# The piecewise linear layer's result: its rounding moved from VectorE to GpSimd, two tiles behind the step between the knots

## The chip, the cores and the metric

The kernel runs on one core of a Trainium2 chip, in one launch. The metric is the device time of that launch in microseconds, as the median of several runs. The core has five engines, each of which works through its own queue of instructions in order: TensorE (PE in the profile, its weight loads PEld), VectorE (DVE), ScalarE (ACT), GpSimd (POOL), and SyncE (SP), which issues DMAs here. They wait for each other through counting semaphores only.

## What is computed

The reference is a transformer trunk of four layers on 16 batches of 128 tokens of width 128: cross-attention and a feed-forward part in each, some of them with experts. The change lies in the feed-forward part of layer 1, which rounds to multiples of 2^-8 and takes a piecewise linear GELU between 33 knots, 0.25 apart:

```python
def pwlin_gelu_basic(x, mantissa_bits_in, mantissa_bits_out):
    xq = float2fix(x, mantissa_bits_in)
    y = jnp.interp(xq, _PWL_X, _PWL_Y)
    y = jnp.where(xq > 4.0, xq, jnp.where(xq < -4.0, jnp.float32(0.0), y))
    return float2fix(y, mantissa_bits_out)
h = jnp.einsum('bsd,df->bsf', x, w1) + b1
h = float2fix(h, MANT_BITS)
h = pwlin_gelu_basic(h, MANT_BITS, MANT_BITS)
h = float2fix(h, MANT_BITS)
out = jnp.einsum('bsf,fd->bsd', h, w2) + b2
return float2fix(out, MANT_BITS)
```

## The kernel before, in words

Eleven stages follow one another; each engine has one function per kind of stage, and a stage begins when all engines have ended the one ahead. The stage here is L1f (`feed_forward` with `N.pwl` set). Its 2048 tokens are four groups g of 512 columns (`NG` = 4), its 512 hidden units four chunks c of 128 partitions (`FC` = 4). So there are 16 hidden tiles of 128x512 f32, numbered n = 4g + c.

A tile goes through these instructions. TensorE makes its bank in PSUM out of three bf16 products (L691). VectorE adds the bias and rounds (L2308, `rounded_hidden`), finds the knot below (L2315) and how far the value lies above it (L2317, both in `knots_of`). ScalarE evaluates GELU at the knot and at the next one (L1725 and L1726). GpSimd takes the difference of the two, the step (L2818). Two tiles later in its own order VectorE multiplies distance and step (L2326) and adds the lower value (L2330, both in `interpolate`), and rounds the result in place in `N.HF` (L2335, `round_result`) by adding and subtracting the constant `ROUND8`. In VectorE's queue the order within tile n is: L2308 of n, L2326 and L2330 of n-2, L2315 and L2317 of n, L2335 of n-2. Tiles 14 and 15 are finished at the stage's end by `finish`.

Once a group's four tiles are rounded (`K.rounded` at 4(g+1)), TensorE contracts it with the f32 second weight (`contract`, also L691, matmuls of f32): 4 x 4 products and the bias, y of group g. TensorE's order is: chunks 0 and 1 of group g, the turned tokens of group g+1, chunks 2 and 3 of group g, then the contract of group g-1. VectorE rounds y (L2384) and adds it to the tokens (L2386): groups 0 and 1 within tiles 8 and 12, behind L2335; group 2 behind tile 15, ahead of the last two interpolations; group 3 at the end.

GpSimd's order is, for each group: rstd of a later group (L2656 or L2653, then L2658), the four steps, a later rstd pair, and the low half of the stage's weights for the next one (`split_weights`, L2663; two of them in group 3). Then, for the next stage, it shifts prepared tokens (L2672), on whose result VectorE's next statistics (L1889) wait.

Of the kernel before, what the change touches and what calls it, by code (L numbers as in the profile page):

```python
# [7 lines left out]
ALU = mybir.AluOpType  # L8
# [8 lines left out]
FC = F // 128  # L17
GB = 4
NG = B // GB
# [3 lines left out]
ROUND8 = 1.5 * 2.0 ** 15  # L23
# [66 lines left out]
def group(g):  # L90
    return slice(GB * g, GB * g + GB)
# [1767 lines left out]
def vector_program(K, dve):  # L1859

    sem = Waiter(dve)
    hi, norms, stats, affines, stages = Tally(), Tally(), Tally(), Tally(), Tally()
    recips, ones_set, chain, scaled = Tally(), Tally(), Tally(), Tally()
    hidden_split, knots, rounded, base_added = Tally(), Tally(), Tally(), Tally()
    chosen_set, indexed, experts_w, experts_b = Tally(), Tally(), Tally(), Tally()
    tiles, own_added, gate_diffs = Tally(), Tally(), Tally()
    routed_norm, second_norm, prepared_norm = {}, {}, {}
# [29 lines left out]
    def shift_of(g, number):  # L1897

        sem.wait_ge(K.rstd_ready, number)
        dve.scalar_tensor_tensor(K.shift[:, group(g)], K.moments[:, group(g), 0], -1.0, K.rstd[:, group(g)], ALU.mult,  # L1900
                                 ALU.mult).then_inc(K.shift_ready, 1)
# [28 lines left out]
    def layer_tokens(N, g):  # L1930

        xs, key = g % 2, (N.name, "x", g)
        if N.gain is None:
            split_lo(K.xT_lo[:, xs], bank_of(key), K.xT_hi[:, xs], key)
        else:
            sem.wait_ge(K.hi_copied, hi.n + 1)
            hi.one()
            dve.tensor_tensor(K.xT_lo[:, xs], K.xT[:, xs], K.xT_hi[:, xs],
                              ALU.subtract).then_inc(K.affine_split, affines.one())
# [351 lines left out]
    def feed_forward(N):  # L2291
        name = N.name
        number, unfinished = {}, []
# [10 lines left out]
        def rounded_hidden(g, c):  # L2304

            n, key = FC * g + c, (name, "h", g, c)
            sem.wait_ge(K.filled, K.fill[key])
            empty(dve.tensor_scalar(N.PW[n % 4][0], bank_of(key), K.col(N.b1, c), ROUND8, ALU.add, ALU.add), key)  # L2308

        def knots_of(g, c):  # L2310

            n = FC * g + c
            r1, knot, _, _ = N.PW[n % 4]
            sem.wait_ge(*K.emptied_at((name, "h", g, c)))
            dve.tensor_scalar(knot, r1, ROUND8 + 0.125, ROUND2, ALU.subtract, ALU.add).then_inc(K.knots, knots.one())  # L2315
            sem.wait_ge(K.knots, knots.n)
            dve.scalar_tensor_tensor(N.above[n % 2], knot, ROUND8 - ROUND2, r1, ALU.add, ALU.subtract).then_inc(K.above_knot, 1)  # L2317

        def interpolate(g, c):
            n = FC * g + c  # L2320
            _, _, y0, step = N.PW[n % 4]
            above = N.above[n % 2]
            y = N.HF[g % 2][:, c, :]
            sem.wait_ge(K.steps_ready, n + 1)
            sem.wait_ge(K.above_knot, n + 1)
            dve.scalar_tensor_tensor(above, above, -4.0, step, ALU.mult, ALU.mult).then_inc(K.stepped, 1)  # L2326
            if g >= 2:
                sem.wait_ge(K.filled, K.fill[name, "y", g - 2])
            sem.wait_ge(K.stepped, n + 1)
            dve.tensor_tensor(y, above, y0, ALU.add).then_inc(K.interpolated, 1)  # L2330

        def round_result(g, c):
            y = N.HF[g % 2][:, c, :]
            sem.wait_ge(K.interpolated, FC * g + c + 1)
            dve.tensor_scalar(y, y, ROUND8, ROUND8, ALU.add, ALU.subtract).then_inc(K.rounded, rounded.one())  # L2335

        def finish(up_to):

            while unfinished and unfinished[0][0] <= up_to:
                tile = unfinished.pop(0)  # L2340
                interpolate(*tile)
                round_result(*tile)

        def hidden(g):
            u = g % 2
            for c in range(FC):
                if N.pwl:
                    rounded_hidden(g, c)
                    late = unfinished.pop(0) if len(unfinished) == 2 else None
                    if late is not None:  # L2350
                        interpolate(*late)
                    knots_of(g, c)
                    if late is not None:
                        round_result(*late)
                    unfinished.append((g, c))
                    if c == 0 and g >= 2:
                        contract(g - 2)
                    if c == 1 and g + 1 < NG:
                        layer_tokens(N, g + 1)
                    if c == 1 and g + 2 < NG:  # L2360
                        shift_of(g + 2, number[g + 2])
                    continue
                sem.wait_ge(*K.emptied_at((name, "h", g, c)))
                dve.tensor_tensor(N.HL[u][:, c, :], N.HF[u][:, c, :], N.HH[u][:, c, :],
                                  ALU.subtract).then_inc(K.hidden_split, hidden_split.one())
# [9 lines left out]
        def contract(g):  # L2375
            key = (name, "y", g)
            acc, bank = N.accumulate[:, group(g), :], bank_of(key)
            v = bank.rearrange("p (b d) -> p b d", b=GB)
            sem.wait_ge(K.filled, K.fill[key])
            if N.pwl:  # L2380
                if g >= 1:
                    sem.wait_ge(K.routed, number["acc", g - 1])
                r = K.xT[:, 0].rearrange("p (b d) -> p b d", b=GB)
                empty(dve.tensor_scalar(r, v, ROUND8, ROUND8, ALU.add, ALU.subtract), key)  # L2384
                sem.wait_ge(*K.emptied_at(key))
                dve.tensor_tensor(acc, acc, r, ALU.add).then_inc(K.routed, chain.one())  # L2386
                number["acc", g] = chain.n
                return
            if N.add_source:
                sem.wait_ge(K.base_added, number["added", g])  # L2390
            empty(dve.tensor_tensor(acc, acc, v, ALU.add), key)
# [243 lines left out]
def gpsimd_program(K, pool):  # L2635

    sem = Waiter(pool)
    norms, stages, masks, shifted, steps = Tally(), Tally(), Tally(), Tally(), Tally()

    def begin():  # L2640
        sem.wait_ge(K.stage_done, 4 * stages.n)
# [18 lines left out]
    def split_weights(n):  # L2660
        high, low = K.halves_of(n)
        sem.wait_ge(K.w_copied, n + 1)
        pool.tensor_tensor(low, K.stage[:, n % 2, 0:K.chunks[n][2]], high, ALU.subtract).then_inc(K.w_split, 1)  # L2663

    def prepare(A, step, g):
        N = A.prepare
        if step == 0:
            rstd(slice(0, 128), group(g), N.twice)
        if step == 2:
            v = N.group(g)  # L2670
            sem.wait_ge(K.scaled, NG * N.number + g + 1)
            pool.tensor_tensor(v, v, N.shift, ALU.add).then_inc(K.shifted, shifted.one())  # L2672
# [133 lines left out]
    def feed_forward(N):  # L2806
        begin()
        if N.then is not None:
            prepare_sort(N.then)
        for g in range(NG + 1):  # L2810
            if g < NG:
                if g + 2 < NG:
                    rstd(slice(0, 128), group(g + 2))
                for c in range(FC if N.pwl else 0):
                    n = FC * g + c
                    _, _, y0, step = N.PW[n % 4]
                    sem.wait_ge(K.interpolands, n + 1)
                    pool.tensor_tensor(step, step, y0, ALU.subtract).then_inc(K.steps_ready, steps.one())  # L2818
            if N.then is not None and g == 2:
                for r in (0, 1):  # L2820
                    rstd(slice(0, 128), group(r))
            if g in (NG - 2, NG - 1) and N.next is not None:
                prepare(N.next, 0, g - NG + 2)
            for n in K.loads_of(N.name, g):
                split_weights(n)
        if N.next is not None:
            prepare(N.next, 2, 0)
            rstd(slice(0, 128), group(0))
            prepare(N.next, 2, 1)
        if N.then is not None:  # L2830
            for r in (2, 3):
                rstd(slice(0, 128), group(r))
            scatter(N.then, 0, range(HB))
        end()

    def prepare_sort(R):
        pool.memset(R.every, 1.0).then_inc(K.every_set, 1)
        sem.wait_ge(K.every_set, R.number + 1)
        pool.affine_select(out=R.earlier, in_=R.every, pattern=[[1, S]], compare_op=ALU.is_gt, fill=0.0, base=0,
                           channel_multiplier=-1)  # L2840
        pool.iota(R.tile_no_u[0:1, :], pattern=[[1, R.NT]], base=0, channel_multiplier=0)
        for v in R.sums[0] + R.sums[1]:
            ins = pool.memset(v[:, 0:4], 0.0)
        ins.then_inc(K.sort_ready, 1)
# [380 lines left out]
```

## Time and profile before

| | |
|---|---|
| median of 3 runs | 1275.94 us (1274.2 to 1277.41) |
| the profiled execution | 1281.78 us, span 1280.0 us |
| PE, PEld | 977.3 us (76%), 721.6 us (56%) |
| DVE, ACT, POOL | 844.2 us (66%), 723.7 us (57%), 550.2 us (43%) |
| the stage L1f | from about 442.5 to about 526.9 us of the span |

Busy times are of the whole span; they average over stages with different limits. Times below are in us from the start of the span; a line such as L2335 is the line of the kernel before. "area" is the large carved area in SBUF, in which most tiles of this stage lie.

### The profile page before, as it was taken

To read this page: it belongs to the slowest core of one execution; us is meant where nothing else is said; L and a number is where in the kernel's file an instruction comes from. 1 tells how busy PE (TensorE), PEld (TensorE's weight loads), DVE (VectorE), ACT (ScalarE), POOL (GpSimd) and SP (SyncE) were. 2 spreads that over 40 slices of the span, in tenths; PEclk is the share of its full clock that TensorE was granted. 3 is DMA by queue.
4 is the path that set the end of the run, shared out by engine and by line. 5 is a ranking of instruction groups with operands and counts; after the bars stand their busy time and mean duration, and the time that the engine had idled before them with its cause. 6 is when DMAs were issued, how large, how long until landed. Compare 5 with 4: busy or idle time off the path is not lost.

```text
span 1280.0 us, 38470 instructions
## 1 busy us (share of the span) xinstructions
PE 977.3 (76%) x15452; PEld 721.6 (56%) x15452; DVE 844.2 (66%) x2286; ACT 723.7 (57%) x1479; POOL 550.2 (43%) x575
## 2 busy tenths in 40 slices
PE   3788767979999755588987589978299966885874
PEld 2456556746767634345664356766187843554763
DVE  4666645787888699678875567766454558675532
ACT  5776454676665543466646567666265575763321
POOL 2565714355436344354352322132541475566132
PEclk9788678999999967689998879999699977876787
DMA  3321232210010000110001000000231221110122
GB/s 102 91 82 43 60 83 71 66 43 27 27 27 27 31 21 8 38 39 12 3 4 43 1 2 4 5 3 1 78 109 31 63 68 41 42 39 27 51 75 77
DMA packets 59723, 53.28 MB, mean 42 GB/s; under 512 B 10590, under 2 KB 47966, under 8 KB 59358
## 3 DMA queue, kind: packets, MB, share of 16 engines
q1 hardware_dynamic: 53777, 41.62, 11.3%
q0 software_dynamic: 4096, 8.40, 2.2%
q8 instruction: 129, 2.11, 0.7%
q10 hardware_dynamic: 1679, 0.81, 0.2%
q14 instruction: 42, 0.34, 0.1%
HBM read 33.90 MB, written 16.25 MB: 39 GB/s over the span
## 4 chain that ended last, share of the span: by engine, by line
PE 44%; DVE 26%; ACT 11%; issue 9%; POOL 6%; DMA 3%; POOLq 1%; ACTq 0%; DVEq 0%; SPq 0%
PE psum L691 16%; PE psum L1237 6%; PE psum L1255 5%; DVE area L1908 4%; POOL sorted_in L2853 3%; PE psum L814 3%; DVE stats L1889 2%; PE psum L698 1%; ACT xn L1348 1%; DVE negm L2044 1%; ACT area L1324 1%; DVE area L2076 1%; DVE area L2179 1%; PE psum L1214 1%; PE psum L863 1%
## 5 line engine op out<-in xcount | busy, mean ns | idle before, releaser
L1324 ACT ACTIVATE area<-psum 128x512 bf16<-128x512 f32 (+4 forms) x214 | 106.9, 525 | 115.2 <-PE psum L691 54.7
L1908 DVE TENSOR_TENSOR area<-psum,area 128x512 bf16<-128x512 f32 (+4 forms) x206 | 117.0, 601 | 38.5 <-ACT area L1324 37.1
L2563 DVE TENSOR_TENSOR area<-area 128x512 bf16<-128x512 f32 x106 | 73.1, 691 | 96.3 <-ACT area L1806 68.5
L1237 PE MATMUL psum<-xT_hi,moe 128*128 128x128 bf16 x848 | 110.3, 229 | 8.9 <-DVE xT_lo L1908 4.5
L1503 ACT ACTIVATE area<-psum 77x1024 f32<-77x1024 f32 (+1 forms) x96 | 92.7, 1016 | 27.3 <-PE psum L814 27.3
L2044 DVE TENSOR_REDUCE negm<-psum 128x4 bf16<-128x308 f32 (+1 forms) x192 | 95.6, 540 | 15.4 <-PE psum L784 15.4
L1255 PE MATMUL psum<-moe,area 128*128 x1272 | 104.9, 223 | 0.9 <-DVE area L2572 0.9
L2663 POOL TENSOR_TENSOR moe<-stage,moe 128x512 bf16<-128x512 f32 x47 | 54.8, 1166 | 117.9 <-ACT moe L1319 117.9
L1237 PEld LDWEIGHTS psum<-xT_hi,moe 128*128 x848 | 81.8, 102 | 20.8 <-issue 11.6
L1237 PE MATMUL psum<-xT_lo,moe 128*128 128x128 bf16 x424 | 93.2, 229 | 0.0
L1255 PEld LDWEIGHTS psum<-moe,area 128*128 128x128 bf16 x1272 | 84.6, 100 | 12.6 <-issue 1.4
L2656 POOL TENSOR_SCALAR rstd<-moments 128x4 f32<-128x4 f32 (+1 forms) x49 | 13.5, 276 | 168.6 <-DVE moments L1893 168.5
L2783 POOL TENSOR_TENSOR area<-area 128x640 bf16<-128x640 f32 x64 | 79.1, 1258 | 0.5 <-ACT area L1659 0.5
L691 PE MATMUL psum<-w_a,area 128*128 128x128 bf16 x880 | 62.8, 224 | 20.6 <-DVE area L1908 13.7
L1806 ACT ACTIVATE area<-psum,L2be 128x128 f32<-128x128 f32 x184 | 52.4, 368 | 42.0 <-PE psum L1237 41.6
L2724 POOL TENSOR_TENSOR area<-area 128x512 bf16<-128x512 f32 x32 | 33.2, 1039 | 90.5 <-DVE area L2063 80.7
L2688 POOL DMA_INDIRECT area<-sorted_out,row_index x32 | 34.3, 1071 | 84.9 <-DMA sorted_out<-area 76.0
L2706 POOL TENSOR_TENSOR area<-area 77x1024 bf16<-77x1024 f32 x32 | 59.9, 1890 | 24.7 <-ACT area L1503 24.7
L691 PEld LDWEIGHTS psum<-w_a,area 128*128 128x128 bf16 x880 | 52.2, 100 | 30.3 <-issue 19.0
L1908 DVE TENSOR_TENSOR xT_lo<-psum,xT_hi 128x512 bf16<-128x512 f32 (+1 forms) x44 | 29.4, 668 | 57.6 <-ACT xT_hi L1324 57.6
L2218 DVE TENSOR_REDUCE area<-psum 128x4 bf16<-128x320 f32 x128 | 55.7, 480 | 8.0 <-PE psum L1009 8.0
L2853 POOL DMA_INDIRECT sorted_in<-w_b,row_index x32 | 33.9, 1058 | 62.8 <-DVE row_index L2525 54.5
(258 smaller groups left out, 2938.3 us busy)
## 6 DMA issues: line engine op xcount, KB each, us to landing
area<-sorted_in SPq DMA_DIRECT2D x22, 256.0 KB, 3.7
sorted_out<-area SPq DMA_DIRECT2D x22, 256.0 KB, 2.5
stage<-in_w_L0m SPq DMA_DIRECT2D x16, 256.0 KB, 2.9
stage<-in_w_L2m SPq DMA_DIRECT2D x16, 256.0 KB, 2.7
stage<-in_w_L3m SPq DMA_DIRECT2D x16, 256.0 KB, 2.8
sorted_in<-area SPq DMA_DIRECT2D x2, 1472.0 KB, 7.3
stage<-in_w_L2a SPq DMA_DIRECT2D x8, 320.0 KB, 3.3
stage<-in_w_L1x SPq DMA_DIRECT2D x6, 320.0 KB, 3.1
```

Source lines behind the costliest of these rows:

```text
L691: ins = pe.matmul(out, lhsT, rhs, start=i == 0, stop=i == len(terms) - 1)
L1237: ins = pe.matmul(bank[:, S * c:S * c + S], lhsT, v, start=n == 0, stop=n == 2)
L1255: ins = pe.matmul(out, v, rhs, start=R.b2 is None and term == 0 and c == 0, stop=term == 2 and c == FC - 1)
L1324: ins = act.activation(out, bank, ACT.Copy)
L1503: act.activation(A.PF[n % 4][0:A.L, :].rearrange("p (k n) -> p k n", k=2), K.ST[0:A.L, 2 * half:2 * half + 2, :], ACT.Exp, scale=A.scale). ...
L1908: ins = dve.tensor_tensor(out, bank, high, ALU.subtract)
L2044: empty(dve.tensor_reduce(K.negm[:, s, 4 * k:4 * k + 4], bank_of(key)[:, 0:4 * L].rearrange("p (h l) -> p h l", h=4), AX.X, ALU.max, negat ...
L2218: empty(dve.tensor_reduce(A.NM[b % 2][:, 96 + 4 * t:100 + 4 * t], bank_of(key)[:, 0:4 * CP].rearrange("p (h l) -> p h l", h=4), AX.X, ALU.max,
L2563: dve.tensor_tensor(R.HL[u], R.HF[u], upper(R.HF[u]), ALU.subtract).then_inc(K.tile_split, tiles.one())
L2706: pool.tensor_tensor(A.PL[n % 4][0:A.L], A.PF[n % 4][0:A.L, :].rearrange("p (h q) -> p h q", h=8), A.PH[n % 4][0:A.L], ALU.subtract).then_ ...
L2783: pool.tensor_tensor(A.PL[n % 4], A.PF[n % 4], A.PH[n % 4], ALU.subtract).then_inc(K.p_split, 1)
L2853: pool.indirect_dma_start(R.rows_in[half], bass.IndirectOffsetOnAxis(ap=K.row_index[:, c, HB * half + b:HB * half + b + 1], axis=0), R.nor ...
```

## The change

The rounding of the result leaves VectorE. GpSimd does the same operation, with the same constants, on the same tile in place. It stands in GpSimd's queue behind the step of the tile two later: after the step of tile n comes the rounding of tile n-2, and it waits for the interpolation of that tile (`K.interpolated`). The roundings of tiles 14 and 15 stand behind the weight splits of group 3, ahead of those listed for g = 4 and ahead of L2672. TensorE's wait on `K.rounded` is as it was, and counts GpSimd's instructions.

```diff
         def finish(up_to):
             while unfinished and unfinished[0][0] <= up_to:
-                tile = unfinished.pop(0)
-                interpolate(*tile)
-                round_result(*tile)
+                interpolate(*unfinished.pop(0))
...
                     knots_of(g, c)
-                    if late is not None:
-                        round_result(*late)
                     unfinished.append((g, c))
...
+        def round_result(n):
+            y = N.HF[n // FC % 2][:, n % FC, :]
+            sem.wait_ge(K.interpolated, n + 1)
+            pool.tensor_scalar(y, y, ROUND8, ROUND8, ALU.add, ALU.subtract).then_inc(K.rounded, 1)
...
                     sem.wait_ge(K.interpolands, n + 1)
                     pool.tensor_tensor(step, step, y0, ALU.subtract).then_inc(K.steps_ready, steps.one())
+                    if n >= 2:
+                        round_result(n - 2)
...
                 prepare(N.next, 0, g - NG + 2)
+            if N.pwl and g == NG:
+                for n in range(FC * NG - 2, FC * NG):
+                    round_result(n)
             for n in K.loads_of(N.name, g):
```

## Rows read from the trace of the kernel before

**Rows 1.** Busy time of each engine in the stage's stretch, instructions, granted clock, DMA.

```profile
443.68:516.58 72.90, 38.04 (x165) 24.72 (x162) 70.63 (x137) 30.44 (x52) 34.51 (x30) 0.68 0.08 25
```

**Rows 2.** Waits from 443 to 528: us in total, times, longest.

```profile
PE psum L691 <- DVE area L2335: 17.9, 4, 7.2
```

**Rows 3.** The four contracts: length, busy PE, PEld, DVE, ACT, POOL, granted clock.

```profile
464.38:472.06 7.68, 7.67 (x37) 6.62 (x37) 7.54 (x13) 3.43 (x8) 2.54 (x2) 0.61 0.01 2
482.78:489.28 6.50, 6.50 (x37) 5.60 (x37) 6.37 (x12) 1.79 (x4) 2.54 (x2) 0.74 0.00 0
501.46:509.38 7.92, 7.92 (x36) 6.67 (x36) 7.73 (x21) 3.81 (x8) 3.44 (x3) 0.59 0.00 0
516.58:525.40 8.82, 8.81 (x36) 7.47 (x36) 1.94 (x11) 4.47 (x9) 2.53 (x3) 0.52 0.09 33
```

**Rows 4.** VectorE in order: start, duration, engine, line, operation, output and input, idle before.

```profile
472.92 0.75 DVE L2308 TENSOR_SCALAR area<-psum,cols 128x512 f32<-128x512 f32 x1 [0.22 <-PE psum L691]
474.91 1.07 DVE L2315 TENSOR_SCALAR area<-area 128x512 f32<-128x512 f32 x1
...
491.12 0.72 DVE L2308 TENSOR_SCALAR area<-psum,cols 128x512 f32<-128x512 f32 x1
...
510.58 0.68 DVE L2384 TENSOR_SCALAR xT<-psum 128x512 f32<-128x512 f32 x1
...
513.36 1.28 DVE L2335 TENSOR_SCALAR area<-area 128x512 f32<-128x512 f32 x1
...
516.00 0.43 DVE L2335 TENSOR_SCALAR area<-area 128x512 f32<-128x512 f32 x1
```

**Rows 5.** VectorE in order, from L2315 of tile 4 to L2315 of tile 5.

```profile
459.37 0.42 DVE L2315 TENSOR_SCALAR area<-area 128x512 f32<-128x512 f32 x1
...
460.43 0.42 DVE L2335 TENSOR_SCALAR area<-area 128x512 f32<-128x512 f32 x1
460.77 0.74 DVE L2308 TENSOR_SCALAR area<-psum,cols 128x512 f32<-128x512 f32 x1
...
462.76 0.42 DVE L2315 TENSOR_SCALAR area<-area 128x512 f32<-128x512 f32 x1
```

**Rows 6.** GpSimd's instructions by line and shape: count, busy us, mean ns, idle before.

```profile
L2715 POOL TENSOR_SCALAR_AFFINE_SELECT area<-area 128x1024 f32<-128x1024 f32 x32 | 34.5, 1097 | 16.1 <-ACT area L1503 16.1
...
L2818 POOL TENSOR_TENSOR area<-area 128x512 f32<-128x512 f32 x16 | 20.6, 1289 | 36.8 <-ACT area L1726 36.8
...
L2839 POOL TENSOR_SCALAR_AFFINE_SELECT area<-area 128x128 bf16<-128x128 bf16 x3 | 1.2, 393 | 0.2
```

**Rows 7.** GpSimd in order: a weight split, and the steps of tiles 4, 9 and 13.

```profile
457.90 1.40 POOL L2663 TENSOR_TENSOR w_a<-stage,w_a 128x640 bf16<-128x640 f32 x1
...
461.23 1.26 POOL L2818 TENSOR_TENSOR area<-area 128x512 f32<-128x512 f32 x1 [0.34 <-ACT area L1726]
...
483.02 1.27 POOL L2818 TENSOR_TENSOR area<-area 128x512 f32<-128x512 f32 x1 [4.32 <-ACT area L1726]
...
501.70 1.27 POOL L2818 TENSOR_TENSOR area<-area 128x512 f32<-128x512 f32 x1 [4.32 <-ACT area L1726]
```

**Rows 8.** All engines in order: the step of tile 0 and L2317 of tile 1.

```profile
446.30 1.53 POOL L2818 TENSOR_TENSOR area<-area 128x512 f32<-128x512 f32 x1 [1.03 <-ACT area L1726]
...
446.74 1.65 DVE L2317 SCALAR_TENSOR_TENSOR psum<-area 128x512 f32<-128x512 f32 x1
```

**Rows 9.** All engines in order, tile 12: a weight split, L2315, L2386.

```profile
492.99 1.39 POOL L2663 TENSOR_TENSOR w_a<-stage,w_a 128x640 bf16<-128x640 f32 x1
493.09 1.58 DVE L2315 TENSOR_SCALAR area<-area 128x512 f32<-128x512 f32 x1
...
496.36 1.56 DVE L2386 TENSOR_TENSOR x<-x,xT 128x512 f32<-128x512 f32 x1
```

**Rows 10.** All engines in order, behind the stage's last contract.

```profile
523.28 1.27 POOL L2672 TENSOR_TENSOR area<-area,wide 128x512 f32<-128x512 f32 x1 [4.22 <-DVE area L1923]
...
526.15 0.69 DVE L2386 TENSOR_TENSOR x<-x,xT 128x512 f32<-128x512 f32 x1
```

More of the change, by code:

```diff
@@ L1863, in vector_program @@
     recips, ones_set, chain, scaled = Tally(), Tally(), Tally(), Tally()
-    hidden_split, knots, rounded, base_added = Tally(), Tally(), Tally(), Tally()
+    hidden_split, knots, base_added = Tally(), Tally(), Tally()
     chosen_set, indexed, experts_w, experts_b = Tally(), Tally(), Tally(), Tally()
@@ L2330, in interpolate @@
             dve.tensor_tensor(y, above, y0, ALU.add).then_inc(K.interpolated, 1)
[L2332 to L2335, printed above, removed]
         def finish(up_to):
             while unfinished and unfinished[0][0] <= up_to:
-                tile = unfinished.pop(0)
-                interpolate(*tile)
-                round_result(*tile)
+                interpolate(*unfinished.pop(0))
         def hidden(g):
```

## The prediction, made before the change was run

> **What bounds the kernel now.** The change touches one of the eleven stages, the feed-forward stage L1f, so I read that stage alone: first the busy times of its stretch, then the four stretches in which TensorE runs a second product, then single instructions of VectorE and GpSimd. From 443.68 to 516.58 VectorE is busy 70.63 of 72.90 us while TensorE, ScalarE and GpSimd are busy 38, 30 and 35 us [rows 1]; the reader should see that VectorE's queue has no gaps here. But there is a second limit. The four contracts wait 17.9 us for VectorE's rounding [rows 2], then run 6.5 to 8.8 us each [rows 3], and in-order TensorE gives VectorE's next group only behind them. At tile 8 VectorE was already waiting for it, 0.22 us before L2308 [rows 4]. I call these places joints: round of tile 3 to contract 0 to L2308 of tile 8; round of 7 to contract 1 to L2308 of tile 12; round of 11 to contract 2 to L2384 of y2; round of 15 to contract 3 to the stage's end.
>
> **What is removed.** Sixteen L2335 on VectorE. One takes 0.42 us, but the next instruction starts 0.34 us after it (460.43 to 460.77) [rows 5]; 0.33 is used below. Tile 14's took 1.28 us because GpSimd held something that it needed [rows 4]. So VectorE loses 15 x 0.33 + 1.2 = 6.1 us of work, and that is the most that the edit could gain if VectorE alone set the pace.
>
> **What is added, and its price.** Sixteen GpSimd tensor_scalars of 128x512 f32, one input, in place. The trace of before has none of that size. From above: L2818, the same shape with two inputs, 1.29 us on average (1.27 for most). From below: half of the one-input L2715 of 128x1024 f32, 1.097 us, gives 0.55. The nearest rows are the one-input L2715 and L2839 (393 ns at 128 elements): 704 ns for 896 more elements, 0.786 ns each, so 393 + 384 x 0.786 = 0.69 us [rows 6]. I take 0.70; that L2839 is bf16 and that the function differs makes it an estimate, with 0.55 and 1.27 as ends. The Trainium skill's page "GPSIMD Engine Reference" (Engine selection) states that GpSimd's one-input work goes at about line rate; at its 1.2 GHz that would be an estimate of 0.43 us, and the sum below would come out at about -0.6 us in place of +0.9.
>
> **What is moved.** The round of tile n-2 stands on GpSimd behind the step (L2818) of tile n. So TensorE's release for contract 0 no longer comes from VectorE's queue in tile 5 but from GpSimd behind step 5; likewise steps 9 and 13 for contracts 1 and 2. The step starts 1.86 us after its tile's L2315 (459.37 to 461.23) [rows 5, 7], since two ScalarE instructions lie between. Queued behind a round on GpSimd are the next step, the weight split L2663 and the rstd pair of each group; round 15 stands ahead of L2672. No DMA is moved.
>
> **Shared access.** VectorE's L2317 took 1.65 us where it met a step on GpSimd [rows 8]; L2315 took 1.58 us in place of 0.42 beside an L2663, and L2386 took 1.56 us behind a step where another took 0.69 [rows 5, 9, 10]: 1.16 us lost, and 0.87. VectorE begins when GpSimd's instruction ends (494.38, L2315 done at 494.67). L2308, L2326 and L2330 read PSUM and show no such stretch. All rows of this kind have GpSimd working on two inputs; whether a one-input round holds VectorE off too has no row. Bounds: nothing, or its whole length; I take the whole length, as every GpSimd row here that VectorE met did so. In the sum below the former would be 0.6 us less. The Trainium skill's page "SBUF — State Buffer" (Who interferes with whom) says that GpSimd and a VectorE instruction in a two-port mode or with two SBUF inputs exclude each other for a whole instruction, which speaks against this change and for the upper bound.
>
> **The sum, joint by joint** (new time against the trace's).
>
> Joint 0. Three L2335 ahead of L2315 of tile 5 are gone: -1.0. But round 1 pushes L2663, which now ends at 459.30, 0.07 ahead of L2315 of tile 4 [rows 5, 7]. Step 3 comes 0.3 earlier, the round adds 0.75 with its hand-over, so L2663 ends at about 459.7 while VectorE would like to start L2315 at 458.7: it begins in effect at 459.6, +0.2. From there to L2315 of tile 5 it was 3.39 us, now 3.06; step 4 (1.27 us) ends 0.07 after VectorE wants to start, so L2315 of tile 5 is at 462.72, as good as unchanged (462.76). Step 5 ends at 462.72 + 1.86 + 1.27 = 465.85, round 3 at 466.6, and contract 0 starts 0.15 later at 466.75, against 464.38 [rows 3]: +2.4. So L2308 of tile 8 moves from 472.92 to 475.3 and VectorE idles there.
>
> Tile 8 to 9. One L2335 less (0.33). L2315 of tile 8, 1.07 us now [rows 4], no longer meets L2663, which does not move with the joint: 0.65. L2384 comes 0.33 earlier, so L2386 starts ahead of step 8 and not behind it: 0.87, with a margin of some 0.1 us. The lag falls to 2.4 - 1.85 = +0.55.
>
> Joint 1. Step 9 ends at 484.29 + 0.55 [rows 7], round 7 at 485.6, contract 1 starts at 485.75 against 482.78: +3.0. It takes 6.50 us, and the first hidden bank another 0.86 (contract 0 ended at 472.06, L2308 came at 472.92): L2308 of tile 12 at 493.1 against 491.12 [rows 4], +2.0. VectorE alone would have been there at about 491.1.
>
> Tile 12 to 13. -0.33, -0.87 as before, and of the 1.16 us that L2315 loses to L2663 [rows 9] about 0.2 stays, as L2663 comes later too: -0.96. Lag 2.0 - 2.16 = -0.15.
>
> Joint 2. Step 13 ends at 502.97 - 0.15, L2315 of tile 14 goes first (0.33), round 11 ends at 503.85, contract 2 starts at 504.0 against 501.46 and ends after 7.92 us at 511.9; L2384 moves from 510.58 to 511.95, +1.35.
>
> Joint 3. From L2384 to L2335 of tile 15 it is 5.42 us now (510.58 to 516.00) [rows 4]. Tile 14's L2335 goes (-1.2); L2386 may wait for L2663, 0 to 0.87, taken as 0.4. So round 15 starts at 516.55 and ends at 517.3, and contract 3 starts at 517.45 against 516.58 [rows 3]: **+0.9 us**. Behind it nothing gets later: L2672 now follows round 15 and puts the chain of L1889, rstd and normalisation about 2.5 us later, so the last L2672 ends at 524.55 + 2.5 = 527.05, while L2386 of the last group ends at 526.84 + 0.9 [rows 10]. That cover is 0.7 us thick; if it is gone, the excess is the cost.
>
> The profiled execution took 1281.78 us (span 1280.0 and 1.78 around it); the median of the runs is 1275.94, 0.5% less. The stage is the same work in both, so I carry the difference over: 1275.94 + 0.9 = 1276.8.
>
> **What the unknowns do.** The round's length enters joint 0 twice (L2663 and round 3), then once at each further joint, and about half a time at tile 12: 5.5 us per us. At 0.55 the sum is +0.1; at 0.9 it is +2.0. With the port and L2386 terms the forecast's own range is -1 to +2.5 us.
>
> **Rivals.**
> (a) The round costs GpSimd what a two-input instruction costs, 1.27 us. For it: most GpSimd rows of this size are that long; against it: L2715. Then 5.5 x 0.57 = 3.1 more, and as a step and a round fill 2.6 us of a 3.06 us tile, L2663 and rstd push the next steps as well; up to ten times 0.57 = 5.7. Slower by +4.0 to +6.6, 1281 in the middle; it decides from about 1.1 us per round. The Trainium skill's "GPSIMD Engine Reference" (its opening) calls GpSimd the wrong choice for plain elementwise work, VectorE being about twice as fast; by that the round would stand near this end.
> (b) Contracts get a lower clock. The granted clock was 0.52 to 0.74 in the four [rows 3]: mostly the 1.2 GHz level, in parts 2.4. TensorE idled 17.9 us ahead of them and idles about as long after the change. Were all as slow as contract 3, the first three would take 1.1, 2.3 and 0.9 more: +4.3, 1281.
> (c) They get a higher clock. Length times clock is 4.6 (8.82 x 0.52) to 4.8 us; at the full clock contract 3 alone gives 4.1 us, and the joints shrink until VectorE's own pace, at most 6.1 us shorter, is the limit. 1271. No contract before had it.
> (d) The round does not hold off VectorE: 0.6 less, 1276.2.
>
> **Chances.** Forecast 0.65, (a) 0.17, (b) 0.08, (c) 0.07, (d) 0.03. A measurement of this kernel tells about 0.3% (3.8 us) from no change. Faster by more: (c) and a little of the forecast, 0.09. Slower: (a) and most of (b), 0.23. Within: 0.68. The range, 1273.0 to 1281.0, takes in the forecast with (d) and the nearer half of (a) and (b).
>
> **What would show it.** Right: contracts 0 to 2 start at or behind the end of a GpSimd round, some 2 to 3 us later than now against their step; VectorE shows idle time, released by TensorE, ahead of L2308 of tiles 8 and 12 (2 to 3 us each) and ahead of L2384 of y2; the two 1.56 us L2386 fall to 0.7; a round takes 0.55 to 0.9 us. Wrong: rounds over 1.1 us; VectorE without gaps at those places; contracts of about 5 us.

## The result, and the profile after

| | before | changed |
|---|---|---|
| median | 1279.83 us (1274.20 to 1284.91, 11 runs) | 1293.51 us (1286.67 to 1299.64, 11 runs) |
| ratio | | 1.0095, 95% interval 1.0067 to 1.0122 |
| profiled execution | 1281.78 us, span 1280.0 | 1284.94 us, span 1283.2 |

The change makes the kernel slower by 0.95%, 9 to 16 us. The forecast was +0.9 us, in a range of -3 to +5 us about the kernel before, with 0.68 on "no change"; the time lies above the range's upper end. The kernel before came out at 1279.83 us in eleven runs, 3.9 us above the three from which the forecast started, so differences are compared here and not times. The profiled execution of the changed kernel is shorter than any of its timed runs, and outside the stage the two traces differ by 5 us. So the stage is compared by a clock of its own below, which runs from the start of the first L2308 to the end of the last addition of y.

Behind `round_result` the lines of the changed kernel have moved: the step is L2815 there (L2818 before), the weight split L2654 (L2663), the shift of prepared tokens L2663 (L2672), the rounding and addition of y L2375 and L2377 (L2384 and L2386). L2805 is the round itself, on GpSimd.

The round, by its line in the changed kernel (count: shortest, median, longest in ns; then who waited for it, in us, and how many times):

```profile
L2805 POOL TENSOR_SCALAR area<-area x16: 1917/1948/2427, 453.4 to 521.1; 128x512 f32<-128x512 f32 x16
...
who waited for it (us, times):
  PE psum L691: 31.3, 4
```

It takes 1.92 us at its shortest and 2.05 on average (32.7 us in 16), where 0.70 was assumed. It is longer than the two-input step beside it (1.27), which was the upper bound. TensorE waits 31.3 us for it, against 17.9 for VectorE's L2335 [rows 2].

Busy times of the changed kernel's stage up to contract 3 (length; PE, PEld, DVE, ACT, POOL; granted clock, DMA):

```profile
442.39:523.14 80.75, 36.30 (x165) 24.55 (x163) 63.57 (x119) 30.43 (x52) 64.89 (x45) 0.71 0.07 23
```

VectorE was busy for 70.63 of 72.90 us [rows 1] and is now for 63.57 of 80.75: its busy time fell by 7 us, and its idle time grew from 2.3 to 17.2 us. GpSimd went from 34.51 to 64.89 us. The rows below are in VectorE's order (start, duration, line, idle before and its releaser). Four of them have the gaps, and the last two show what followed in the stage's tail:

```profile
476.43 0.75 DVE L2308 TENSOR_SCALAR area<-psum,cols 128x512 f32<-128x512 f32 x1 [5.06 <-PE psum L691]
...
497.61 0.75 DVE L2308 TENSOR_SCALAR area<-psum,cols 128x512 f32<-128x512 f32 x1 [5.46 <-PE psum L691]
...
516.33 0.69 DVE L2375 TENSOR_SCALAR xT<-psum 128x512 f32<-128x512 f32 x1 [1.90 <-PE psum L691]
...
525.37 0.87 DVE L1889 BATCH_NORM_STATS2 stats<-area 128x6 f32<-128x128 f32 x4 [4.95 <-POOL area L2663]
...
531.54 0.69 DVE L1923 TENSOR_TENSOR area<-area,wide 128x512 f32<-128x512 f32 x1 [3.18 <-ACT area L1357]
532.15 0.68 DVE L2375 TENSOR_SCALAR xT<-psum 128x512 f32<-128x512 f32 x1
```

The first three are the joints of tiles 8 and 12 and of y2, at the places that were forecast; only the first of them had an idle time before, of 0.22 us [rows 4]. The fourth is in the stage's tail. The next rows show how the first joint comes late: GpSimd from the step of tile 4 to the round of tile 3, and then TensorE's contract 0:

```profile
461.52 1.51 POOL L2815 TENSOR_TENSOR area<-area 128x512 f32<-128x512 f32 x1
463.11 1.93 POOL L2805 TENSOR_SCALAR area<-area 128x512 f32<-128x512 f32 x1
465.01 1.49 POOL L2815 TENSOR_TENSOR area<-area 128x512 f32<-128x512 f32 x1
466.47 2.36 POOL L2805 TENSOR_SCALAR area<-area 128x512 f32<-128x512 f32 x1
...
468.97 2.05 PE L691 MATMUL psum<-area 128*128 128x128 f32 x8 [10.99 <-POOL area L2805]
```

No idle time stands between GpSimd's instructions here. A step and a round fill 3.2 us or more, while VectorE's tile is down from 3.39 to 3.05 us: GpSimd has become the engine that sets the pace ahead of the joints, and contract 0 starts 26.58 us behind the first L2308, where it started 20.70 behind it.

### The profile page after: what moved, and what is told of

Read it like the earlier page. It is cut to its first block, busy times and chain, and to the rows that moved or that the text cites. A ratio compares the mean times of both kernels' runs of the same rounds, so it can differ in the third digit from the quotient of the medians.

```text
span 1283.2 us, 38470 instructions
## 1 busy us (share of the span) xinstructions
PE 966.7 (75%) x15452; PEld 714.1 (56%) x15452; DVE 839.3 (65%) x2270; ACT 723.7 (56%) x1479; POOL 582.8 (45%) x591
## 4 chain that ended last, share of the span: by engine, by line
PE 42%; DVE 25%; ACT 12%; issue 9%; POOL 8%; DMA 4%; POOLq 1%; ACTq 0%; DVEq 0%; SPq 0%
PE psum L691 16%; PE psum L1237 6%; PE psum L1255 5%; DVE area L1908 4%; POOL sorted_in L2855 2%; PE psum L814 2%; DVE stats L1889 2%; ACT xn L1348 2%; DVE negm L2044 2%; ACT area L1324 1%; PE psum L698 1%; DVE area L2179 1%; POOL area L2805 1%; DVE area L2076 1%; DVE area L2218 1%
## 5 line engine op out<-in xcount | busy, mean ns | idle before, releaser
L2654 POOL TENSOR_TENSOR moe<-stage,moe 128x512 bf16<-128x512 f32 x47 | 54.9, 1169 | 116.9 <-ACT moe L1319 116.9
L1503 ACT ACTIVATE area<-psum 77x1024 f32<-77x1024 f32 (+1 forms) x96 | 92.7, 1017 | 26.0 <-PE psum L814 26.0
L2679 POOL DMA_INDIRECT area<-sorted_out,row_index x32 | 33.9, 1060 | 85.8 <-DMA sorted_out<-area 77.0
L2649 POOL TENSOR_TENSOR rstd<-rstd,cols 128x4 f32<-128x4 f32 (+1 forms) x53 | 58.1, 1096 | 4.4
```

The source lines that it names most:

```text
L1503: act.activation(A.PF[n % 4][0:A.L, :].rearrange("p (k n) -> p k n", k=2), K.ST[0:A.L, 2 * half:2 * half + 2, :], ACT.Exp, scale=A.scale). ...
L2649: pool.tensor_tensor(r, r, K.col("half", 0, n)[parts, :], ALU.pow).then_inc(K.rstd_ready, 1)
```

## The experiments

The experiments were to tell three theories apart. Price: the round takes long, and its time lies on the way to the contracts. Place: whatever stands behind the step of two tiles later comes too late, at any price. Occupancy: GpSimd's added work holds VectorE off, as its steps and weight splits did in the kernel before [rows 8, 9]. The table has the start of contracts 0 to 3 and the end of the stage, in us from the first L2308, and the ratio of times to the kernel before. The kernel with the single prices, which only serves for the length of instructions, is not in it.

| kernel | one round on GpSimd, median us | contracts 0, 1, 2, 3 start | stage ends | time ratio (95%) |
|---|---|---|---|---|
| before | (VectorE) | 20.70, 39.10, 57.78, 72.90 | 83.16 | 1 |
| before, second trace | (VectorE) | 20.71, 39.58, 58.26, 73.37 | 81.89 | |
| changed | 1.95 | 26.58, 45.59, 66.99, 80.75 | 91.73 | 1.0095 (1.0067 to 1.0122) |
| changed, second trace | 1.95 | 26.57, 46.68, 67.15, 82.66 | 93.64 | 1.0091 (1.0064 to 1.0118) |
| half the columns | 1.07 | 23.66, 43.07, 61.52, 74.82 | 85.80 | 1.0049 (1.0018 to 1.0081) |
| cheap form, unrounded | 0.62 | 22.77, 40.42, 59.57, 71.47 | 82.45 | 0.9999 (0.9984 to 1.0014) |
| two cheap instructions | 0.62 + 0.64 | 24.19, 45.32, 66.60, 79.07 | 90.07 | 1.0077 (1.0052 to 1.0102) |
| round ahead of the step | 2.03 | 23.10, 39.59, 57.59, 72.68 | 83.67 | 1.0029 (1.0006 to 1.0052) |
| one wait more, rounds on VectorE | (VectorE) | 22.34, 41.88, 60.58, 74.21 | 83.27 | 1.0002 (0.9973 to 1.0031) |
| extra GpSimd work, rounds on VectorE | (1.93, spare) | 23.05, 40.74, 59.04, 75.68 | 85.82 | 1.0014 (0.9987 to 1.0042) |
| last tiles on VectorE | 11 rounds of 2.08 (mean) | 21.49, 38.16, 55.46, 70.52 | 79.55 | 0.9995 (0.9975 to 1.0014) |
| the same with two cheap instructions | 11 x (0.73 + 0.91) (means) | 22.55, 39.91, 58.60, 74.58 | 83.98 | 1.0032 (1.0014 to 1.0051) |

A contract takes 5.0 to 8.9 us in these traces; in the kernel before the shortest had a granted clock of 0.74 and the longest 0.52 [rows 3]. So a single stage end is uncertain by a few us. The start of contract 0 has no contract ahead of it and is steadier: 20.70 and 20.71 in the two traces of the kernel before, 26.58 and 26.57 in those of the changed one.

**Half the columns.**

```diff
-            pool.tensor_scalar(y, y, ROUND8, ROUND8, ALU.add, ALU.subtract).then_inc(K.rounded, 1)
+            pool.tensor_scalar(y[:, 0:256], y[:, 0:256], ROUND8, ROUND8, ALU.add, ALU.subtract).then_inc(K.rounded, 1)
```

> The round on GpSimd works on the first 256 columns of each tile only; the other 256 stay unrounded. Place in the queue, waits and count are those of the changed kernel. Price theory (the 1.92 us of a round stand on the way to the contracts): a round falls to about 1.0 us, and at 5.5 us of time per us of round the kernel gets about 5 us faster than the changed one, some 3 us over the kernel before. Place theory (whatever stands behind the step comes too late): little changes, 9 us or more over the kernel before. Occupancy theory (VectorE is held off by GpSimd): VectorE's waits halve, 5 us over.

```profile
L2805 POOL TENSOR_SCALAR area<-area x16: 1062/1072/1293, 453.5 to 516.1; 128x256 f32<-128x256 f32 x16
```

The row is its round's, by line as above: 1.07 us, 0.88 less than the changed kernel's. The stage falls from 91.7 and 93.6 to 85.8 us and the time from +0.95% to +0.49%: 6 us less than the changed kernel, where the price theory had 5. What stays, 6.3 us over the kernel before (2.3 to 10.4), is more than that theory's 3, near the 5 of the occupancy theory and, by its upper end, not clear of the place theory's 9. So this run alone does not decide between the three.

**Round ahead of the step.**

```diff
                 for c in range(FC if N.pwl else 0):
                     n = FC * g + c
                     _, _, y0, step = N.PW[n % 4]
+                    if n >= 2:
+                        round_result(n - 2)
                     sem.wait_ge(K.interpolands, n + 1)
                     pool.tensor_tensor(step, step, y0, ALU.subtract).then_inc(K.steps_ready, steps.one())
-                    if n >= 2:
-                        round_result(n - 2)
```

> On GpSimd the round of tile n-2 stands ahead of the step of tile n and not behind it; nothing else differs from the changed kernel. The round can start when L2330 is done, 0.1 us behind the start of L2315, and ends 2.0 us behind it, where the changed kernel ends it 5.05 us behind it (1.86 + 1.27 + 1.92). Price theory and place theory: three contracts start 3 us earlier, the kernel is within 3 us of the one before. Occupancy theory: GpSimd's work is the same, so about 12 us over the kernel before stay.

Contracts start 3.5, 6.0, 9.4 and 8.1 us earlier than in the changed kernel, and the time is 0.29% over the kernel before (0.06 to 0.52). GpSimd does the same work at the same price and is busy for 64.6 of 72.7 us up to contract 3, yet at most 6.7 of the 9 to 16 us are left. So occupancy in itself is not the loss; what counts is what of the price lies between the last interpolation of a group and its contract.

**One wait more**, in the kernel before.

```diff
                 sem.wait_ge(K.rounded, FC * (g + 1))
+                if g + 1 < NG:
+                    sem.wait_ge(K.steps_ready, FC * (g + 1) + 2)
```

> The kernel before, rounding on VectorE, with one wait more: TensorE starts the contracts of groups 0 to 2 only when the step of the tile two behind the group's last is done on GpSimd. Place theory: this is all of the change's lateness that does not hang on the price; contracts start about 1.7 us later at three joints, of which one has 1 us of slack: 3 to 5 us over the kernel before, or more if the place alone explains the loss. Price theory: 1.5 to 4 us, and the rest of the 12 us comes from the round's 1.92 us. Occupancy theory: no change.

Contracts 0 to 3 start 1.6, 2.8, 2.8 and 1.3 us later than in the first trace of before, yet the time does not move (1.0002). All theories but occupancy had expected 1.5 us or more, so the result as it stands is the one that occupancy named; the interval allows up to 4 us. The lateness that the place brings without the round's price is thus at most 4 of the 9 to 16 us.

**Extra work on GpSimd**, in the kernel before.

```diff
                     pool.tensor_tensor(step, step, y0, ALU.subtract).then_inc(K.steps_ready, steps.one())
+                    if n >= 2:
+                        sem.wait_ge(K.spare_done, n - 1)
+                        pool.tensor_scalar(spare, spare, ROUND8, ROUND8, ALU.add, ALU.subtract).then_inc(K.spare_done, 1)
```

> The kernel before, rounding on VectorE, with a GpSimd tensor_scalar of the same form on a spare tile behind each step (14 of them); nobody waits for them. Occupancy theory: GpSimd is as full as in the changed kernel and holds off VectorE as often; at least half of the 12 us appear. Price and place theory: GpSimd's 3.2 us per tile fit into VectorE's 3.39, so 0 to 3 us, out of weight splits and rstd that come later.

The time ratio is 1.0014 (0.9987 to 1.0042), and contract 3 starts 2.8 us later than in the first trace of before. GpSimd is nearly as full as in the changed kernel, busy for 62.7 of the 75.7 us up to contract 3. The interval's upper end is 5.4 us, less than the half of the loss that the occupancy theory had named as its least. So occupancy explains less than half, and possibly nothing.

**Single prices**, in the kernel before.

```diff
                     pool.tensor_tensor(step, step, y0, ALU.subtract).then_inc(K.steps_ready, steps.one())
+                    sem.wait_ge(K.spare_done, n + 1)
+                    form = n // 2 if n < 12 else None
+                    if form == 0:
+                        ins = pool.tensor_scalar(spare, spare, ROUND8, ROUND8, ALU.add, ALU.subtract)
+                    elif form == 1:
+                        ins = pool.tensor_scalar(spare, spare, ROUND8, None, ALU.add)
+                    elif form == 2:
+                        ins = pool.tensor_tensor(spare, spare, spare, ALU.subtract)
+                    elif form == 3:
+                        ins = pool.tensor_copy(spare, spare)
+                    elif form == 4:
+                        ins = pool.tensor_scalar(spare[:, 0:256], spare[:, 0:256], ROUND8, ROUND8, ALU.add, ALU.subtract)
+                    else:
+                        ins = pool.tensor_scalar(spare, spare, 2.0, 1.0, ALU.mult, ALU.add)
+                    ins.then_inc(K.spare_done, 1)
```

> The kernel before with one GpSimd instruction more behind each step, on a spare tile of 128x512 f32 for which nobody waits, two tiles each of: tensor_scalar with two operations, tensor_scalar with one, tensor_tensor, tensor_copy, tensor_scalar on 256 columns, and from tile 10 on tensor_scalar with multiply and add. It asks what makes a round cost 1.92 us. If each operation costs: one operation takes about 1.1 us and the copy 0.7. If it is the form: one operation takes 1.9 as well, and the copy or the two-input tensor_tensor (1.27) less. 256 columns: 1.07, as in the run with half the width.

GpSimd in order in this kernel (start, duration): L2826 adds and subtracts, L2828 only adds, L2830 is the two-input form with the spare tile as both inputs, L2834 has 256 columns, L2836 multiplies and adds.

```profile
455.16 2.13 POOL L2826 TENSOR_SCALAR area<-area 128x512 f32<-128x512 f32 x1
...
462.07 1.49 POOL L2828 TENSOR_SCALAR area<-area 128x512 f32<-128x512 f32 x1
...
468.02 1.03 POOL L2830 TENSOR_TENSOR area<-area 128x512 f32<-128x512 f32 x1
...
491.14 1.07 POOL L2834 TENSOR_SCALAR area<-area 128x256 f32<-128x256 f32 x1
...
495.19 0.62 POOL L2836 TENSOR_SCALAR area<-area 128x512 f32<-128x512 f32 x1
```

Neither expectation fits: it is not the count of operations (one add 1.49, multiply and add together 0.62) and not the instruction as such. The price of a GpSimd tensor_scalar depends on which operations it is given, by a factor of three at one shape (0.62 to 1.92). Every short tensor_scalar of these runs multiplies first and adds second; a multiply alone, or an add ahead of a multiply, was not run. The copy, in the list by shape (count, busy us, mean ns, idle before), is as short as multiply and add:

```profile
L2832 POOL COPY area<-area 128x512 f32<-128x512 f32 x2 | 1.2, 606 | 0.0
```

**The cheap form in the round's place.**

```diff
-            pool.tensor_scalar(y, y, ROUND8, ROUND8, ALU.add, ALU.subtract).then_inc(K.rounded, 1)
+            pool.tensor_scalar(y, y, 1.0, 0.0, ALU.mult, ALU.add).then_inc(K.rounded, 1)
```

> The changed kernel, with the round's place, waits and count, but GpSimd multiplies by 1 and adds 0 in place of adding and subtracting the constant, so the result stays unrounded; the run with single prices showed 0.62 us for this form on 128x512 against 1.92. It puts the price near the 0.70 us that the prediction took, and so tests the rest of its sum. Price theory: contracts 0 to 3 start 2.2, 2.8, 2.4 and 0.5 us later than in the kernel before, counted from the stage's first L2308, and the time is 0.5 us over the kernel before (the sum at 0.62 us per round), within 0.3% in any case. Place theory: most of the 0.9% stays.

```profile
L2805 POOL TENSOR_SCALAR area<-area x16: 612/618/842, 453.4 to 513.1; 128x512 f32<-128x512 f32 x16
...
472.57 0.75 DVE L2308 TENSOR_SCALAR area<-psum,cols 128x512 f32<-128x512 f32 x1 [1.72 <-PE psum L691]
...
491.49 0.75 DVE L2308 TENSOR_SCALAR area<-psum,cols 128x512 f32<-128x512 f32 x1 [3.22 <-PE psum L691]
...
516.08 0.87 DVE L1889 BATCH_NORM_STATS2 stats<-area 128x6 f32<-128x128 f32 x4 [3.07 <-POOL area L2663]
```

The rows are the round's, and VectorE's gaps at tiles 8 and 12 and in the tail. This is the change at the price that the prediction took, within 0.1 us. The time ratio is 0.9999 (0.9984 to 1.0014) against the sum's +0.04%. Contracts start 2.1, 1.3, 1.8 and -1.4 us later than in before's first trace, where 2.2, 2.8, 2.4 and 0.5 were expected. Joint 0 is as worked out. The later ones are up to 1.9 us earlier, in a trace whose first three contracts took 0.8 us less than before's in sum; the tail, from contract 3 to the end, is 0.7 us longer (10.98 us against 10.26) although contract 3 took 1.1 us less. So the sum's agreement with the time is in part luck: terms that it missed go opposite ways. But the place and the count of instructions are the changed kernel's, and the loss is gone: it hangs on the price.

**Two cheap instructions for the round.**

```diff
-            pool.tensor_scalar(y, y, ROUND8, ROUND8, ALU.add, ALU.subtract).then_inc(K.rounded, 1)
+            pool.tensor_scalar(y, y, 1.0, ROUND8, ALU.mult, ALU.add).then_inc(K.raised, 1)
+            raised.one()
+            sem.wait_ge(K.raised, raised.n)
+            pool.tensor_scalar(y, y, 1.0, -ROUND8, ALU.mult, ALU.add).then_inc(K.rounded, 1)
```

> The changed kernel, with each round on GpSimd as two instructions, multiply by 1 and add the constant, multiply by 1 and subtract it; the result is the same. Two times 0.62 and a hand-over make about 1.35 us in place of 1.92. Price theory: at 5.5 us per us, 3 us less than the changed kernel, 0.5 to 0.7% over the kernel before, a little above the run with half the columns (1.07 us). Form is not the point (two instructions cost twice the fixed part): no gain over the changed kernel.

```profile
L2808 POOL TENSOR_SCALAR area<-area x16: 614/621/847, 459.5 to 526.1; 128x512 f32<-128x512 f32 x16
```

The row is the first of the two. It adds the same constant `ROUND8` as the round and takes a third of its time, so it is not the constant that makes the round long. The time ratio is 1.0077 (1.0052 to 1.0102), some 2 us less than the changed kernel's; the two intervals overlap, so a gain is not shown, and neither theory is excluded. Contract 0 starts 2.4 us earlier than in the changed kernel, as the lower price would have it. The four contracts then took 33.2 us in this trace, more than in any other (31.0 in both of before), which adds to its stage.

**Last tiles on VectorE**: the last tile of each group and tile 14 are rounded there again, and the other rounds stand ahead of the step on GpSimd.

```diff
+                    if late is not None and late[1] == FC - 1:
+                        round_last(*late)
...
+                    if n >= 2 and (n - 2) % FC != FC - 1:
+                        round_result(n - 2)
                     sem.wait_ge(K.interpolands, n + 1)
                     pool.tensor_tensor(step, step, y0, ALU.subtract).then_inc(K.steps_ready, steps.one())
-                    if n >= 2:
-                        round_result(n - 2)
...
-                sem.wait_ge(K.rounded, FC * (g + 1))
+                last = g == NG - 1
+                sem.wait_ge(K.rounded, (FC - 1) * (g + 1) - last)
+                sem.wait_ge(K.last_rounded, g + 1 + last)
```

> The round stands ahead of the step on GpSimd, and the last tile of each group (3, 7, 11, 15) and tile 14 are rounded on VectorE again, where the kernel before does it; GpSimd keeps eleven rounds. Price theory with the joints: contracts are released by VectorE, as early as before or up to 1 us earlier, and VectorE saves eleven times 0.33 us, part of which goes to the shared access: 0 to 4 us under the kernel before. Place theory: the same. Occupancy theory: eleven of sixteen parts of the loss stay, 8 us over the kernel before.

```profile
464.19 2.05 PE L692 MATMUL psum<-area 128*128 128x128 f32 x8 [5.63 <-DVE area L2338]
...
480.86 2.05 PE L692 MATMUL psum<-area 128*128 128x128 f32 x8 [2.71 <-DVE area L2338]
...
498.16 2.05 PE L692 MATMUL psum<-area 128*128 128x128 f32 x8 [3.39 <-DVE area L2338]
...
513.22 2.05 PE L692 MATMUL psum<-area 128*128 128x128 f32 x8 [8.35 <-DVE area L2338]
```

These are the starts of its four contracts: VectorE's round (L2338) releases them again. Eleven rounds of 2 us still stand on GpSimd, and the loss is gone: 0.9995 (0.9975 to 1.0014). Occupancy would have kept 8 us of it. So occupancy is out, and the price at the joints is left. The stage is the shortest of all traces, 79.55 us, but its four contracts took 27.7 us together against 31.0 in the kernel before, and the time confirms no gain.

**The same with two cheap instructions.**

```diff
+            pool.tensor_scalar(y, y, 1.0, ROUND8, ALU.mult, ALU.add).then_inc(K.raised, 1)
...
+            pool.tensor_scalar(y, y, 1.0, -ROUND8, ALU.mult, ALU.add).then_inc(K.rounded, 1)
```

> Rounds on GpSimd as two multiply-and-add instructions, ahead of the step; the last tile of each group and tile 14 rounded on VectorE. GpSimd then needs about 2.7 us per tile, less than VectorE's 3.06, and the step is not held up (1.4 us fit into the 1.86 us before it). The run with whole rounds in these places had a stage of 79.55 us against 83.16. Price theory: the stage is 1 us shorter still or about the same, the time 0.1 to 0.4% under the kernel before. Occupancy theory: no shorter than with whole rounds.

The expectation missed: the ratio is 1.0032 (1.0014 to 1.0051), where the kernel with whole rounds had 0.9995, with intervals that just touch. The rows show all engines in order at tile 5, first in this kernel (L2835 is the step, L2321 and L2339 are VectorE's distance and its round):

```profile
462.08 1.43 POOL L2835 TENSOR_TENSOR area<-area 128x512 f32<-128x512 f32 x1
462.42 1.64 DVE L2321 SCALAR_TENSOR_TENSOR psum<-area 128x512 f32<-128x512 f32 x1
...
463.83 1.34 POOL L2835 TENSOR_TENSOR area<-area 128x512 f32<-128x512 f32 x1 [0.33 <-ACT area L1730]
463.98 1.48 DVE L2339 TENSOR_SCALAR area<-area 128x512 f32<-128x512 f32 x1
```

Then the same place with whole rounds, where the three lines are L2829 (two steps in one row), L2320 and L2338:

```profile
461.95 0.70 DVE L2320 SCALAR_TENSOR_TENSOR psum<-area 128x512 f32<-128x512 f32 x1
...
462.47 2.71 POOL L2829 TENSOR_TENSOR area<-area 128x512 f32<-128x512 f32 x2
462.56 1.49 DVE L2338 TENSOR_SCALAR area<-area 128x512 f32<-128x512 f32 x1
```

VectorE's round meets a step in both (1.48 and 1.49 us in place of 0.42). What differs is the meeting ahead of it: behind the two short instructions the step is early enough to meet L2321 (1.64 us in place of 0.70), and contract 0 starts 1.06 us later than with whole rounds. Over the whole stage it is not so: that line takes 1.00 us on average here and 1.04 with whole rounds. So the rows explain the start of contract 0, and the rest of the difference stays open; the four contracts took 30.4 us here and 27.7 there. No kernel here is shown to be faster than the kernel before.

**The changed kernel again, and the kernel before again.**

> The changed kernel once more, beside the runs above, for a second trace of the same stage. All theories: about 1% over the kernel before; contracts 0 to 3 start some 6, 6, 9 and 8 us later, counted from the stage's first L2308, and about 2 us more are lost behind contract 3, where L1889 waits for L2672's place in GpSimd's queue.

> The kernel before, unchanged, for a second trace of its stage: how much of its 83.16 us, and of its contracts' 7.8, 6.6, 8.0 and 8.9 us, is the clock of that one execution. All theories: 80.5 to 84 us, VectorE without gaps.

The table has these second traces. The changed kernel's contracts 0 and 2 start within 0.2 us of the first trace's, contracts 1 and 3 are 1.1 and 1.9 us later, as contracts 0 and 2 took longer. The means of the two stages are 82.5 us before and 92.7 changed: +10.2 us, within the 9 to 16 of the whole. The four contracts together took 31.0 and 31.0 us before, 29.3 and 32.2 in the changed kernel.

## Why the prediction was wrong, point by point

**The step that failed is the price.** "I take 0.70; ... with 0.55 and 1.27 as ends": one round took 1.92. The estimate interpolated two rows of another operation [rows 6], and the upper end held that one input cannot cost more than two. Both are wrong for add and subtract. This sets off the prediction's own sign of being wrong, rounds over 1.1 us. At 0.62 us in the same place the sum (+0.5 us) and the measured ratio of 0.9999 (within 1.9 us) agree, in part by luck, as said above.

**What the price is worth was under-sized, in the joints and behind them.** With 1.92 the sum would have said 0.9 + 5.5 x 1.22 = +7.6, where the stage shows +10.2. Of this, contract 3 starts 8.6 us later and the tail behind it is 1.6 us longer, by the means of two traces each.

In the joints, contracts 0 to 3 start 5.9, 6.5, 9.2 and 7.9 us late in the first traces, where 2.4, 3.0, 2.5 and 0.9 were worked out. Rival (a) named why this grows faster than the price, but it did not enter the slope: step and round together exceed VectorE's tile, so GpSimd falls behind. The three stages at 0.62, 1.07 and 1.95 us (82.45, 85.80 and 92.7 as mean) give (85.80 - 82.45) / 0.45 = 7.4 and (92.7 - 85.80) / 0.88 = 7.8 us per us in place of 5.5. The first two are single traces, and the changed kernel's four contracts took some 1.4 us more in the mean than theirs, so this slope is an estimate.

The tail does not belong to the slope. From the start of contract 3 to the stage's end it is 10.98 to 11.00 us in all six traces with round 15 on GpSimd, with rounds of 0.62 to 2.03 us and contracts of 6.9 to 8.9 us, and 8.5 to 10.4 us in the seven others. So "Behind it nothing gets later" failed at every price. The prediction had the chain behind L1889 2.5 us later and contract 3 0.9 us later, 1.6 us apart, which left its cover of 0.7 us. Against the start of contract 3 the chain comes 2.5 us later: L1923, a link of it that stands in VectorE's queue ahead of the rounding of the last y, started 5.93 us behind that start and now starts 8.40 us behind it. Before, VectorE then waited 2.2 us for contract 3:

```profile
522.51 0.69 DVE L1923 TENSOR_TENSOR area<-area,wide 128x512 f32<-128x512 f32 x1 [3.19 <-ACT area L1357]
525.42 0.69 DVE L2384 TENSOR_SCALAR xT<-psum 128x512 f32<-128x512 f32 x1 [2.22 <-PE psum L691]
```

In the changed kernel the rounds of tiles 14 and 15 push L2663, L1889 waits 4.95 us for it, and L2375 starts at 532.15, directly behind L1923, although contract 3 ended at 530.0. The addition behind it (L2377) meets the last L2663 and takes 1.25 us in place of 0.69. The wait of 2.1 us hangs on contract 3, which took 6.9 us here; where it took 8.8 or 8.9 (two cheap instructions, round ahead of the step), the wait is 0.2 us or less.

**The joints** are where they were said to be, and TensorE releases VectorE there after 5.06, 5.46 and 1.90 us of idling (2 to 3 forecast). Moving the release back to VectorE takes the loss away with the rounds still on GpSimd.

**What was removed** came out nearly as worked: the tile without other work is 3.05 us (3.06), and VectorE is busy for 7 us less, where 6.1 us had been worked out from starts.

**The two slow L2386** of 1.56 us are 0.69 us now (480.21 and 501.38), as worked out.

**Shared access** was over-sized for this instruction: the sum took the round's whole length as holding VectorE off. L2317 lost at most 0.29 us beside a round, so the lower bound, nothing, was nearer. Beside a step it still took up to 1.65 us.

**The rivals.** (a) was right in kind, wrong in its limit: the price is not that of a two-input instruction but half as much again, and +12 us lies beyond its +4.0 to +6.6. Its closing sentence does not bring the round near 1.27 either: twice VectorE's 0.42 us [rows 5] is 0.84, nearer to 0.70. (b) and (c), the clock: single contracts took 6.5 to 8.9 us before and 6.7 to 8.8 after, and the sums of four given above do not differ by more than they do between two traces of one kernel. The clock blurs single traces and is not the cause.

## What to carry to other kernels

Before an elementwise instruction is moved to GpSimd, time that operation at that shape; rows of another operation were no bound here, not even those with more inputs. Ask next whether the moved work stands between a group's last result and the engine that waits for the group. There each microsecond counted several times over, while the same work on a tile for which nobody waits cost 0.14% (-0.13 to 0.42). And where a chain is pushed back, look in every queue for what stands behind one of its links, and do not lean on a thin cover out of one trace: the 0.7 us counted here was gone at every price.

## What the runs showed of the hardware that was not expected

On GpSimd a tensor_scalar of 128x512 f32 took 0.62 us as multiply and add, 1.49 as one add, 1.92 as add and subtract (1.07 on 256 columns). The Trainium skill's page "GPSIMD Engine Reference" (Engine selection) puts one-input work at about line rate. By the prediction's estimate from that, 0.43 us, the first form takes half as long again and the others 3.5 and 4.5 times as long; the measurements decide.

The long form also lets VectorE in. The rows show the changed kernel with all engines in order, two rounds and what VectorE did beside them:

```profile
453.37 2.05 POOL L2805 TENSOR_SCALAR area<-area 128x512 f32<-128x512 f32 x1
453.65 0.99 DVE L2317 SCALAR_TENSOR_TENSOR psum<-area 128x512 f32<-128x512 f32 x1
...
456.62 1.97 POOL L2805 TENSOR_SCALAR area<-area 128x512 f32<-128x512 f32 x1
457.71 0.42 DVE L2315 TENSOR_SCALAR area<-area 128x512 f32<-128x512 f32 x1
458.16 0.70 DVE L2317 SCALAR_TENSOR_TENSOR psum<-area 128x512 f32<-128x512 f32 x1
```

At the start of a round L2317 loses 0.29 us of the round's 2.05; in the middle of one, L2315 and L2317 take their plain 0.42 and 0.70 us. Beside the two-input step the same L2317 lost 0.95 us [rows 8]. The Trainium skill's page "SBUF — State Buffer" (Who interferes with whom) has a VectorE instruction with two SBUF inputs contend with a GpSimd instruction that reads SBUF, by a lock held for the whole instruction. The step's rows agree with it; for the round the trace does not. Why add and subtract are slow on GpSimd, and what they do in the time in which VectorE is let in, no run here shows.
